# Statistics of a second layer norm moved from VectorE's batch-norm operations to sums on VectorE and squares on ScalarE

### What does this kernel compute?

```python
def _layernorm(x, axis=-1, eps=1e-05):
    m = jnp.mean(x, axis=axis, keepdims=True)
    v = jnp.var(x, axis=axis, keepdims=True)
    return (x - m) / jnp.sqrt(v + eps)
...
    # layer 0: relu([x, adj x / deg] W^T)
    x = _layernorm(x + _L0_gnn_ref(x, adj, L0_gnn_W), axis=-1)
    # layer 1: hypergraph conv -> relu -> layer_norm -> hypergraph conv, + its own input
    x = _layernorm(x + _L1_gnn_ref(x, adj, L1_gnn_W1, L1_gnn_b1, L1_gnn_gamma, L1_gnn_beta, L1_gnn_W2, L1_gnn_b2), axis=-1)
```

### Which lines change?

`pre2` is formed by the same operation, which now also gives its sum along the features. One small VectorE operation turns the two sums into minus the means. ScalarE squares the centred residual (the mean enters as bias) with a sum of the squares, behind its `scale_edges` and ahead of its copy of u. VectorE's early slot then has one operation for variance plus epsilon. `bn_stats` and `bn_aggr` of this norm go; the shift becomes a plain product, and the last graph's output adds minus the mean.

```diff
+            def square_pre2(i, c):
+
+                act.wait_ge(s_mean2, nth(i, c))
+                if later(i, c, 1):
+                    act.wait_ge(s_veps2, nth(i, c - 1))
+                for g in range(2):
+                    if later(i, c, 1) or g > 0:
+                        act.wait_ge(s_sq2, nth(i, c, 2, g) - 1)
+                    nc.scalar.activation(centred2[:, :], pre2[:, c % 2, g], ACT.Square, bias=minus_mean2[:, c % 2, g:g + 1],
+                                         accum_out=sq2[:, g:g + 1]).then_inc(s_sq2, 1)
...
                 if live(i, c + 1):
                     copy_adj_t(i, c + 1)
                     scale_edges(i, c + 1)
+                if live(i, c - 2):
+                    square_pre2(i, c - 2)
                 if live(i, c):
                     act.wait_ge(s_u_ps, nth(i, c))
...
                     nc.vector.scalar_tensor_tensor(
                         out=pre2[:, c % 2, g], in0=x1_b2[:, c % 2, g], scalar=2.0, in1=ps_f[g],
-                        op0=ALU.mult, op1=ALU.add).then_inc(s_pre2, 1)
+                        op0=ALU.mult, op1=ALU.add, accum_out=total2[:, g:g + 1]).then_inc(s_pre2, 1)
+                dve.wait_ge(s_pre2, nth(i, c, 2, 1))
+                nc.vector.tensor_scalar(minus_mean2[:, c % 2], total2[:, :], -1.0 / D, None, ALU.mult).then_inc(s_mean2, 1)
...
-                if is_last(i, c - 2):
-                    gather(i, c - 3, pre2[:, (c - 3) % 2], stats2, s_pre2, s_stats2)
                 if live(i, c - 3):
-                    if is_last(i, c - 3):
-                        dve.wait_ge(s_shift2, nth(i, c - 4))
-                    merge(i, c - 3, stats2, mv2, veps2, s_mv2, s_veps2)
+                    dve.wait_ge(s_sq2, nth(i, c - 3, 2, 1))
+                    if later(i, c - 3, 1):
+                        dve.wait_ge(s_rstd2, nth(i, c - 4))
+                    nc.vector.tensor_scalar(veps2[:, :], sq2[:, :], 1.0 / D, EPS_LN, ALU.mult, ALU.add)\
+                        .then_inc(s_veps2, 1)
...
                 if live(i, c - 2) and not is_last(i, c - 1):
                     add_residual(i, c - 2)
-                    gather(i, c - 2, pre2[:, c % 2], stats2, s_pre2, s_stats2)
                 if live(i, c - 3):
                     dve.wait_ge(s_rstd2, nth(i, c - 3))
-                    nc.vector.scalar_tensor_tensor(out=shift2[:, (c - 3) % 2], in0=mv2[:, :, 0], scalar=-1.0,
-                                                   in1=rstd2[:, (c - 3) % 2],
-                                                   op0=ALU.mult, op1=ALU.mult).then_inc(s_shift2, 1)
+                    nc.vector.tensor_tensor(shift2[:, (c - 3) % 2], minus_mean2[:, (c - 3) % 2], rstd2[:, (c - 3) % 2],
+                                            ALU.mult).then_inc(s_shift2, 1)
```

More of the change, by code:

```diff
@@ L121, in gnn_hypergraph_kernel @@
         pre2 = sb("pre2", [P, 2, 2, D])
-        stats2 = sb("stats2", [P, 2, 6])
-        mv2 = sb("mv2", [P, 2, 2])
+        total2 = sb("total2", [P, 2])
+        minus_mean2 = sb("minus_mean2", [P, 2, 2])
+        centred2 = sb("centred2", [P, D])
+        sq2 = sb("sq2", [P, 2])
         veps2 = sb("veps2", [P, 2])
@@ L233, in gnn_hypergraph_kernel @@
         s_pre2 = sem("pre2_ready")
-        s_stats2 = sem("stats2_ready")
-        s_mv2 = sem("mv2_ready")
+        s_mean2 = sem("minus_mean2_ready")
+        s_sq2 = sem("sq2_ready")
         s_veps2 = sem("veps2_ready")
@@ L818, in step @@
                     dve.wait_ge(s_out, nth(i, c - 4, 2, 1))
-                    nc.vector.tensor_scalar(out_sb[:, (c - 3) % 2, 1], pre2[:, (c - 3) % 2, 1], mv2[:, 1, 0:1],
-                                            rstd2[:, (c - 3) % 2, 1:2], ALU.subtract, ALU.mult).then_inc(s_out, 1)
+                    nc.vector.tensor_scalar(out_sb[:, (c - 3) % 2, 1], pre2[:, (c - 3) % 2, 1],
+                                            minus_mean2[:, (c - 3) % 2, 1:2], rstd2[:, (c - 3) % 2, 1:2],
+                                            ALU.add, ALU.mult).then_inc(s_out, 1)
                 if live(i, c + 2):
```

### What does the profiler show before the change?

How to read it: one execution, slowest core, us unless ns; L and a number is a source line. 1 busy time by engine, 2 the same in 40 slices (tenths; PEclk the granted TensorE clock), 3 DMA queues, 4 the chain that set the end, 5 groups by cost and what they waited for, 6 DMA issues and landing times.

```text
span 429.2 us, 9382 instructions
## 1 busy us (share of the span) xinstructions
PE 418.4 (97%) x3007; PEld 388.2 (90%) x3007; DVE 381.3 (89%) x1228; ACT 289.8 (68%) x689; POOL 226.5 (53%) x334
## 2 busy tenths in 40 slices
PE   8999999999999999999999999999999999999992
PEld 6789999999999999999999999999999999999991
DVE  3587899999999999999999999999999999999886
ACT  3675676766777676677767666776766677676572
POOL 1345555455655545565654566565456656544541
PEclk9999999999999999999999999999999999999998
DMA  6512223543234453343455434334444432211002
GB/s 193 150 40 51 44 56 88 86 87 62 66 73 63 86 88 87 59 65 78 60 87 88 86 63 69 71 60 87 87 88 67 67 73 55 63 38 38 26 26 73
DMA packets 44089, 31.05 MB, mean 72 GB/s; under 512 B 6909, under 2 KB 43530, under 8 KB 44042
## 3 DMA queue, kind: packets, MB, share of 16 engines
q1 hardware_dynamic: 42954, 29.28, 34.7%
q10 hardware_dynamic: 1088, 1.18, 0.8%
HBM read 22.03 MB, written 8.42 MB: 71 GB/s over the span
## 4 chain that ended last, share of the span: by engine, by line
PE 95%; ACT 2%; DMA 1%; DVE 1%; issue 1%; POOL 0%; POOLq 0%; ACTq 0%; DVEq 0%
PE bank L991 47%; PE bank L1088 22%; PE bank L1003 6%; PE bank L1066 6%; PE bank L965 3%; PE bank L1024 3%; PE bank L1102 2%; PE bank L981 2%; DMA adj_sb<-in_adj_dram 1%; PE bank L984 1%; PE bank L902 1%; PE bank L868 1%; PE bank L922 0%; PE bank L893 0%; PE bank L916 0%
## 5 line engine op out<-in xcount | busy, mean ns | idle before, releaser
L390 POOL TENSOR_TENSOR rstd<-veps,minus_half 128x2 f32<-128x2 f32 x64 | 45.0, 703 | 107.6 <-DVE veps L689 107.4
L478 ACT ACTIVATE h<-bank,vec_cols 128x256 f32<-128x256 f32 x128 | 53.8, 471 | 45.6 <-PE bank L991 45.6
L301 POOL TENSOR_TENSOR h_sq<-h_sq 128x256 f32<-128x256 f32 x62 | 44.5, 739 | 51.2 <-ACT h_sq L486 51.2
L1088 PE MATMUL bank<-w2c_high,h_high 128*128 128x258 f32 x256 | 68.4, 293 | 0.2 <-ACT h_high L482 0.2
L1088 PE MATMUL bank<-w2c_low,h_high 128*128 128x258 f32 x256 | 65.3, 282 | 0.0
L694 DVE TENSOR_TENSOR h_low<-h,h_high 128x512 fp32r<-128x512 f32 x64 | 44.4, 693 | 17.0 <-ACT h_high L482 14.0
L991 PE MATMUL bank<-u_t_high,w1t_low 128*128 128x256 f32 x256 | 51.6, 283 | 0.0
L991 PE MATMUL bank<-u_t_low,w1t_high 128*128 128x256 f32 x256 | 51.5, 283 | 0.0
L991 PE MATMUL bank<-u_t_high,w1t_high 128*128 128x256 f32 x256 | 51.4, 282 | 0.0
L515 ACT ACTIVATE yb_high<-bank 128x256 fp32r<-128x256 f32 x64 | 24.6, 385 | 36.6 <-PE bank L991 33.2
L1088 PEld LDWEIGHTS bank<-w2c_high,h_high 128*128 128x128 f32 x256 | 48.7, 190 | 0.5 <-DVE q_sb L705 0.4
(11 more groups left out here) (118 smaller groups left out, 1125.1 us busy)
## 6 DMA issues: line engine op xcount, KB each, us to landing
x_sb<-in_x_dram SPq DMA_DIRECT2D x32, 256.0 KB, 5.3
out_dram<-out_sb SPq DMA_DIRECT2D x32, 256.0 KB, 5.1
adj_sb<-in_adj_dram SPq DMA_DIRECT2D x30, 128.0 KB, 5.0
hub_sb<-in_adj_dram SPq DMA_DIRECT2D x30, 128.0 KB, 5.1
dn_wide<-dn_rows SPq DMA_DIRECT2D x30, 128.0 KB, 3.9
w_raw<-in_L_gnn_W_dram ACTq DMA_DIRECT2D x2, 512.0 KB, 4.1
w_raw<-in_L_gnn_W_dram SPq DMA_DIRECT2D x1, 512.0 KB, 4.4
dn_rows<-dn SPq DMA_DIRECT2D x30, 1.0 KB, 4.4
```

The source lines that it names most:

```text
L301: ops.tensor_tensor(h_sq2[:, b], h_sq[:, 2 * b], h_sq[:, 2 * b + 1], ALU.add).then_inc(s_h_sq2, 1)
L390: nc.gpsimd.tensor_tensor(rstd, veps[:, :], minus_half[:, :], ALU.pow).then_inc(s_rstd, 1)
L478: nc.scalar.activation(h[:, m], z_banks(i, c)[b][:, (m % 2) * 2 * P:(m % 2 + 1) * 2 * P], ACT.Relu, bias=b1_col[:, m:m + 1]).then_inc(s_h, 1)
L1088: last = mm(ps_q[g][:, 0:D + 2], h_split[part][:, m, g, :], w2c[other][:, m, :], start=((part, m, other) == (HIGH, 0, HIGH)), stop=((part, ...
```

### How fast was the old version?

| | before |
|---|---|
| median of 3 runs | 429.81 us |
| profiled execution | 431.06 us, span 429.2 us |
| TensorE matmul busy | 418.4 us (97%), 3007 instructions |
| VectorE busy | 381.3 us (89%), 1228 instructions |
| ScalarE busy | 289.8 us (68%), 689 instructions |
| GpSimd busy | 226.5 us (53%), 334 instructions |
| mean granted TensorE clock | 0.996 |

### What happened to the run time?

The edit cost 0.56% of the run time.

The changed kernel takes 432.12 us (median of 10 runs, 431.04 to 433.48) against 429.82 us before (10 runs, 428.97 to 431.16): slower by 0.56%, ratio 1.0056 with a 95% interval of 1.0036 to 1.0075. That is 2.30 us: small, but clear of noise.

What follows compares the result with a forecast made beforehand. The prediction took TensorE to bound the kernel where the change acts. Its likeliest sum was 429.8 us before + 0 for VectorE's work + 0.3 = 430.1 us, with a range of 429.0 to 434.5 us.

Steps and rivals of the forecast that it cites:

- TensorE bounds the middle steps: Middle steps: TensorE's products follow one another without a listed wait; the chain that ended last lies on it for 95%.
- work taken off VectorE wins nothing there: VectorE, each step: two reductions of about 415 ns and their merge go, ending no TensorE wait; 0 us over 32 steps.
- the two squares with their sums: ScalarE, each step: 0.6 to 0.7 us each, 1.2 to 1.4 us in all, landing in its 1.12 us wait.
- The forecast overflow: ScalarE, each step: 0.1 to 0.3 us of the squares exceeds its wait and delays the following copy of y.
- The risk for the slower side: Some 30 steps: squares and wait take 1.6 us, 0.15 us above the room; 4.5 us, about 434.5 us; slower 0.35.
- The room of 1.45 us: Each step, from ScalarE's wait through VectorE to TensorE's weight load: 1.12 + 0.24 + 0.09 us fit, less with signalling.
- the last steps change the time by 0 to 0.3 us either way: Drain, where statistics lie near the end: about 0 to 0.3 us faster or slower.
- the likeliest outcome: Whole kernel: same time as before, chance 0.57, against 0.08 faster and 0.35 slower.

### Why was the prediction wrong about the end and right about the middle?

The main cause: ScalarE keeps a fixed order of work, and at the end of the program the new squares wait in it for a mean that comes late, with the copy of the last pair's u (an operand of its z product) and then an output held up behind them. Most of the loss, 1.48 of 2.39 us, is that copy. With the new statistics on the last three pairs alone the kernel took 432.20 us (ratio 1.0057 to the kernel before); with them on all pairs but the last three it took 429.92 us (ratio 0.9999, interval 0.9978 to 1.0019). So the slowdown of 2.3 us lies in the last steps.

- That TensorE bounds the middle steps, and that work taken off VectorE wins nothing there: right. A step takes 12.49 us before and after, though VectorE's busy time fell by 29 us.
- That the two squares with their sums take 1.2 to 1.4 us and fit in a step: right. They take 1.26 us, and the middle steps are no longer for it. The forecast overflow of 0.1 to 0.3 us into the copy of y was too much: the copy of u starts 1.09 us behind its product in both kernels, since the squares just fill the time in which ScalarE waited. The risk for the slower side was put there (4.5 us from 30 steps), and nothing of it came. The room of 1.45 us that the prediction worked out was not tried beyond these 1.26 us.
- That the last steps change the time by 0 to 0.3 us either way: wrong, and this is the step that failed. They cost 2.39 us, counted from the last full step's product f to the end (24.38 against 21.99 us). The prediction took the room for the squares from a middle step, and for the last steps counted statistics alone, without a row: that the squares stand ahead of other work there too had no term in its sum. In a middle step u is ready only after the squares have begun. In the last full step TensorE makes u early, in the midst of the q products: it is done at about 407.31 + 1.05 = 408.36 us, while the squares ahead of the copy start only at 408.81, when their mean is there. The copy comes at 409.95, and TensorE stands idle for 1.24 us. With u copied first in that one step, the wait was gone, that time to the end fell by 1.58 us, and the kernel took 430.12 us.
- A second piece sat one step on: pair 29's output stood behind pair 30's squares, and pair 31's residual, which reuses the output's source buffer, waited for it. It cost 0.52 us of the 2.39. With that output also written first, the time to the end fell by another 0.93 us to 21.87 us, as the residual then came 0.44 us sooner than before the change, and the kernel took 429.03 us, not told apart from before (ratio 0.9986, interval 0.9967 to 1.0005).
- The third piece is the cost in itself: in the last pair the variance stands 2.28 us behind the start of the residual with sums and squares, against 1.92 us with `bn_stats` and its merge, 0.36 us more.
- The predicted 430.1 us was 2.0 us too low. That the range of 429.0 to 434.5 us held the time was luck: it reached up so far for a cost in the middle steps, which did not come, and not for the one at the end, which did. A change of 0.56% is small, as the likeliest outcome had it, but it is clear of noise and lies on the slower side.

The Trainium skill's page "Perfetto Trace Analysis", in its section "Tensor Engine Instruction (MATMUL, LD_WEIGHTS)", calls ScalarE's and VectorE's execution queues "strict FIFO". The trace agrees: ScalarE sat idle for 1.04 us before the squares, the last 0.45 us of it (408.81 - 408.36) with u's product already done, and did not take the copy first.

### What carries over to other kernels?

In a software pipeline, a new operation put into an engine's order has to be checked against each step that differs, the last full one and the drain (the steps behind it, in which no new pair starts) above all: there the same line of code stands between other producers and consumers. Operations that wait for something late belong behind those whose input is there and whose consumer is the bound engine. Compare two traces from one event near the end to the end, not only by span, or a difference at the start hides one of the same size at the end.

### What did the runs show of the hardware that was not expected?

The eight transposes of the first weights took 1.97 us in the profiled execution before and 1.10 us in the one after, though the change leaves that part of the program as it was. They and a later product, before and then after (timelines of the start):

```profile
6.66 1.97 PE L868 MATMUL bank<-ident,w_raw 128*128 128x128 f32 x8
...
13.55 0.63 PE L991 MATMUL bank<-wab_high,x_t_low 128*128 128x512 f32 x2
```

```profile
6.02 1.10 PE L884 MATMUL bank<-ident,w_raw 128*128 128x128 f32 x8
...
11.37 0.63 PE L1007 MATMUL bank<-wab_high,x_t_low 128*128 128x512 f32 x2
```

By the later product the two are 2.18 us apart (13.55 - 11.37). The profile's granted clock reads 1.00, the level of 2.4 GHz, in both from 5 to 15 us. All four experiments' profiles show 1.09 or 1.10 us for the eight transposes. The runs of the kernel before spread over 428.71 to 431.52 us, 2.8 us; such a start, worth 2.2 us in its profile, may be a part of that, but which runs had it is not shown, and what decides it was not tried.

Two squares with their accumulator reads took 1.26 us, within the estimate of 1.2 to 1.4 us; that VectorE's accumulator read takes only 83 ns, against ScalarE's 200 ns, was not known ahead.
